# All row moments first, selection rounds ahead of the rotation, four tiles of second-batch scores in the prologue

## What was changed

The moments of all eight groups are taken in turn 0 and their inverse roots in three calls instead of eight, with the loads of all rows issued ahead of the tables of the rotation. In each turn VectorE's third slot now stands before the rotation's products. The plan of the first batch ends at 1.02 of the turns instead of 1.25. The index operands of batch 1 are loaded in turn 6 instead of turn 7, and the eight chunks of its tiles 0 to 3 are scored in turn 7, two a slot, so that beside batch 0 only its other 16 chunks are left.

```diff
--- before.py
+++ after.py
@@ -85,7 +85,6 @@
 NTURN = 6
 NEXT_TURNS = {41: 0, 43: 1}
 TURNS = {0: (2, 3), 1: (4, 5)}
-FIRST_AT = {0: range(0, 1), 1: range(1, 3), 2: range(3, EARLY)}
 AHEAD = [c for c, chunk in enumerate(CHUNKS) if chunk[0] < 4]
 BEHIND = [c for c, chunk in enumerate(CHUNKS) if chunk[0] >= 4]
 
@@ -103,10 +102,6 @@
     wide = [span(k)[1] for k in range(NSTEP)]
     done = [sum(wide[:k + 1]) / sum(wide) for k in range(NSTEP)]
     start = windows(0.0, 0.955)
-    chunks_at = [[] for _ in range(NSTEP)]
-    for c, aim in enumerate(chunk_times(start, 0.02)):
-        if aim >= 0.0:
-            chunks_at[max(len(FIRST_AT), next(k for k in range(NSTEP) if done[k] >= aim))].append(c)
     events = {}
     todo = [(done[k + 1] if k + 1 < NSTEP else 2.0, "norm", n) for n, k in enumerate(GROUP_END)]
     todo += [(done[GROUP_END[n - 1] - 1] if n else -1.0, "max", n) for n in range(NGRP)]
@@ -115,7 +110,7 @@
         p = max([x for x in range(PAIRS) if start[x] <= when], default=0)
         r = int(ROUNDS * max(when - start[p], 0) / (start[p + 1] - start[p]))
         events.setdefault((p, min(ROUNDS, r)), []).append((what, n))
-    return chunks_at, events
+    return events
 
 
 
@@ -125,7 +120,7 @@
 HEADS_FROM = 4
 
 
-FIRST_END = 1.25
+FIRST_END = 1.02
 
 
 def plan_first():
@@ -143,7 +138,7 @@
     return chunks_at, rounds_at
 
 
-CHUNKS_AT, EVENTS = plan_batch()
+EVENTS = plan_batch()
 
 
 def laid_out(chunks, first, last):
@@ -166,16 +161,14 @@
 def chunks_of(b, k):
 
 
-    if b == 0:
-        out = [(1, c) for c in [*FIRST_AT.get(k, []), *CHUNKS_AT[k]]]
-    else:
-        out = [(b + 1, c) for c in BEHIND_AT[k]]
+    out = [(b + 1, c) for c in BEHIND_AT[k]]
     if b + 2 < B:
         out += [(b + 2, c) for c in AHEAD_AT[k]]
     return out
 
 
 FIRST_CHUNKS, FIRST_ROUNDS = plan_first()
+SECOND_AT = {SLOTS * (2 * B - 1 - FIRST) + x: AHEAD[at:at + 2] for x, at in enumerate(range(0, len(AHEAD), 2))}
 QK_DMAS = 2 * 2 * len(Q_RUNS)
 BOUND_DMAS = 2 * 2
 INDEX_DMAS = 2
@@ -391,7 +384,7 @@
         w = sb("w", [P, NW], F32)
         cos = sb("cos", [P, S], F32)
         sin = sb("sin", [P, S], F32)
-        power = sb("power", [P, NT], F32)
+        power = sb("power", [P, NA, NT], F32)
         same_head = sb("same_head", [P, P], F32)
         gram = sb("gram", [P, 2, P], F32)
         gram_sq = sb("gram_sq", [P, 2, P], F32)
@@ -399,11 +392,11 @@
         head_sum = sb("head_sum", [P, 2], F32)
         head_product = sb("head_product", [P, 1], F32)
         xs = sb("xs", [P, NA, NT, D], F32)
-        stats = sb("stats", [P, NT, 6], F32)
-        mv = sb("mv", [P, 2, NT, 2], F32)
-        rstd = sb("rstd", [P, 2, NT], F32)
-        shift = sb("shift", [P, 2, NT], F32)
-        var = sb("var", [P, 2, NT], F32)
+        stats = sb("stats", [P, NA, NT, 6], F32)
+        mv = sb("mv", [P, NA, NT, 2], F32)
+        rstd = sb("rstd", [P, NA, NT], F32)
+        shift = sb("shift", [P, NA, NT], F32)
+        var = sb("var", [P, NA, NT], F32)
         xn = sb("xn", [P, NT, D], F32)
         xT = sb("xT", [P, 3, BANK], F32)
         by_cos = sb("by_cos", [P, 2, BANK], F32)
@@ -456,6 +449,7 @@
 
 
 
+        NORMED = (range(0, 1), range(1, 2), range(2, NA))
         NHEAD, NINDEX = 4, 5
         SPLIT = ["q", "k", "iq0", "iq1", "ik"]
         BANK_OF = {"iq0": 5, "iq1": 0, "ik": 5}
@@ -488,16 +482,15 @@
             sp.dma_start(ident[:], t["ident"]).then_inc(s_id, 16)
             sp.dma_start(w[:], t["w"]).then_inc(s_w, 16)
             sp.dma_start(same_head[:], t["same_head"]).then_inc(s_same, 16)
-            load(1)
+            for n in range(1, NA):
+                load(n)
             sp.dma_start(cos[:], t["cos"]).then_inc(s_tab, 16)
             sp.dma_start(sin[:], t["sin"]).then_inc(s_tab, 16)
             sp.dma_start(identb[:], t["identb"]).then_inc(s_tab, 16)
-            for n in range(2, NA):
-                load(n)
             for m in range(NA + 1):
                 if m < NA:
                     store_index(m)
-                if m == NA - 1:
+                if m == NA - 2:
 
                     sp.wait_ge(s_st[1], 16 * 2)
                     sp.wait_ge(sel.s_dots, NCHUNK)
@@ -525,18 +518,17 @@
                     for p, r in FIRST_ROUNDS[slot(m, q)]:
                         sel.select(dve, picks, 0, p, r)
 
-            def moments(n):
-                x = xs[:, n]
+            def collect(n):
+
                 dve.wait_ge(s_x[n], 16)
-                dve.wait_ge(s_var, n)
                 for j in range(NT):
-                    chain.mark(nc.vector.bn_stats(stats[:, j], x[:, j]))
+                    chain.mark(nc.vector.bn_stats(stats[:, n, j], xs[:, n, j]))
+
+            def moments(group):
                 chain.wait()
-                if n >= 2:
-
-                    dve.wait_ge(s_rstd, n - 1)
-                for j in range(NT):
-                    last = nc.vector.bn_aggr(mv[:, n % 2, j], stats[:, j])
+                for n in NORMED[group]:
+                    for j in range(NT):
+                        last = nc.vector.bn_aggr(mv[:, n, j], stats[:, n, j])
                 last.then_inc(s_var, 1)
 
             def rope(n, a):
@@ -589,28 +581,35 @@
                 chain.link(nc.vector.tensor_scalar(bound["row"][:], bound["row"][:], bound["value"][:, 3:4], None, ALU.add))
 
             nc.vector.memset(q_op[:], 0.0).then_inc(s_init, 1)
+            collect(0)
             moments(0)
+            collect(1)
             moments(1)
             for m in range(NA + 1):
-                if m + 2 < NA:
-                    moments(m + 2)
                 if m == 0:
                     mask_gram()
+                    collect(2)
+                    collect(3)
                     sum_rows()
+                    collect(4)
+                    collect(5)
                     multiply_heads()
+                    collect(6)
+                    collect(7)
+                    moments(2)
                 if m == 1:
                     largest_head()
                 if m == 2:
                     bound_row()
                 fill(m, 0)
                 fill(m, 1)
+                fill(m, 2)
                 if m:
                     if m == 1:
                         nc.vector.memset(k_op[:], 1.0).then_inc(s_init, 1)
                         dve.wait_ge(s_tab, 48)
                     rope(m - 1, 0)
                     rope(m - 1, 1)
-                fill(m, 2)
                 fill(m, 3)
 
             for p, r in FIRST_ROUNDS[-1]:
@@ -625,15 +624,17 @@
                         act.wait_ge(s_v, 2 * m)
                     for c in FIRST_CHUNKS[slot(m, q)]:
                         sel.keep_positive(act, 0, c)
+                    for c in SECOND_AT.get(slot(m, q), ()):
+                        sel.keep_positive(act, 1, c)
 
             def normalise(n):
 
-                act.wait_ge(s_rstd, n + 1)
+                act.wait_ge(s_rstd, min(n, 2) + 1)
                 if n:
                     act.wait_ge(s_t, n)
                 for j in range(NT):
-                    last = nc.scalar.activation(xn[:, j], xs[:, n, j], ACT.Identity, bias=shift[:, n % 2, j:j + 1],
-                                                scale=rstd[:, n % 2, j:j + 1])
+                    last = nc.scalar.activation(xn[:, j], xs[:, n, j], ACT.Identity, bias=shift[:, n, j:j + 1],
+                                                scale=rstd[:, n, j:j + 1])
                 last.then_inc(s_xn, 1)
 
             def turned(n):
@@ -705,18 +706,20 @@
                 if slot(m, q) is not None:
                     for c in FIRST_CHUNKS[slot(m, q)]:
                         sel.combine(pool, chain, 0, c)
-
-            def rstd_of(n):
+                    if slot(m, q) == min(SECOND_AT):
+                        sel.begin_combine(chain, 1)
+                    for c in SECOND_AT.get(slot(m, q), ()):
+                        sel.combine(pool, chain, 1, c)
+
+            def rstd_of(group):
 
                 roots.restart()
-                pool.wait_ge(s_var, n + 1)
-                if n >= 2:
-                    pool.wait_ge(s_xn, n - 1)
-                e = n % 2
-                roots.link(nc.gpsimd.tensor_scalar(shift[:, e], mv[:, e, :, 0], -1.0, None, ALU.mult))
-                roots.link(nc.gpsimd.tensor_scalar(var[:, e], mv[:, e, :, 1], EPS, None, ALU.add))
-                roots.link(nc.gpsimd.tensor_tensor(rstd[:, e], var[:, e], power[:], ALU.pow))
-                nc.gpsimd.tensor_tensor(shift[:, e], shift[:, e], rstd[:, e], ALU.mult).then_inc(s_rstd, 1)
+                pool.wait_ge(s_var, group + 1)
+                n = slice(NORMED[group].start, NORMED[group].stop)
+                roots.link(nc.gpsimd.tensor_scalar(shift[:, n], mv[:, n, :, 0], -1.0, None, ALU.mult))
+                roots.link(nc.gpsimd.tensor_scalar(var[:, n], mv[:, n, :, 1], EPS, None, ALU.add))
+                roots.link(nc.gpsimd.tensor_tensor(rstd[:, n], var[:, n], power[:, n], ALU.pow))
```

(10 more changed lines are left out.)

## The computation

```python
h = layernorm(x)                                  # x: 4 x 1024 x 128
Q, K, V = split(h @ qkv_w.T)                      # 16 heads of 8
Q, K = rope(Q), rope(K)
iq, ik, iw = h @ iq_w.T, h @ ik_w.T, h @ iw_w.T   # 4 index heads of 64; one key; 4 weights
index_scores = sum(relu(iq . ik) * iw, over the 4 index heads)      # 1024 x 1024 a batch
top_mask = the 64 largest causal index_scores of each row
attn = softmax(Q K / sqrt(8) where top_mask, else hidden)
x = x + (attn @ V) @ wo_w.T
x = x + gelu(layernorm(x) @ w1 + b1) @ w2 + b2
```

## Where the time went without the edit

| | before |
|---|---|
| median of 3 runs | 757.59 us |
| profiled execution, its own time | 758.49 us |
| span of its profile | 756.6 us |
| granted TensorE clock, mean | 0.921 |

### Its profile

One profiled execution on the slowest core, in us unless ns is written; L12 is line 12 of the kernel. 1 busy time (PEld: TensorE's weight loads), 2 busy tenths in 40 slices (PEclk: granted clock), 3 DMA queues, 4 the chain that ended last, 5 costly groups with the idle time before them and its releaser, 6 DMA issues. The chain is left out here.

```text
span 756.6 us, 16059 instructions
## 1 busy us (share of the span) xinstructions
PE 608.7 (80%) x6060; PEld 245.8 (32%) x6060; DVE 479.6 (63%) x1128; ACT 496.7 (66%) x764; POOL 326.2 (43%) x431
## 2 busy tenths in 40 slices
PE   4787788800787998988988898998998898869996
PEld 2333333300322232232322323222223222247774
DVE  4668776799166889669798786798992000043441
ACT  3576766520566886878787687887888888724432
POOL 2378776750499672547672554866000000010110
PEclk9988888965789999999999899999999999959999
DMA  7022143551001235330318214123128420022210
GB/s 203 1 84 84 48 139 113 146 181 42 3 0 40 46 77 92 85 88 26 86 26 138 59 33 113 30 57 78 46 51 177 108 69 19 2 85 66 80 49 29
DMA packets 32415, 54.86 MB, mean 73 GB/s; under 512 B 3120, under 2 KB 22608, under 8 KB 29264
## 3 DMA queue, kind: packets, MB, share of 16 engines
q1 hardware_dynamic: 31760, 51.72, 26.7%
q0 software_dynamic: 576, 2.10, 0.9%
HBM read 38.57 MB, written 15.20 MB: 71 GB/s over the span
## 5 line engine op out<-in xcount | busy, mean ns | idle before, releaser
L1183 ACT ACTIVATE probs<-ps_s 128x1024 f32<-128x1024 f32 (+3 forms) x352 | 268.2, 818 | 37.6 <-PE ps_s L1069 35.9
L351 DVE MATCH_REPLACE8 index<-best,index 128x256 f32<-128x256 f32 (+7 forms) x256 | 188.0, 741 | 0.0
L348 DVE MAX8 best<-index 128x8 f32<-128x256 f32 (+7 forms) x256 | 180.4, 746 | 10.7 <-DVEq L206 10.7
L1085 PE MATMUL ps_o<-probs,v_op 128*9 128x512 f32 (+3 forms) x1536 | 163.2, 498 | 5.8 <-ACT out_t L1190 5.4
L1065 PE MATMUL ps_s<-hidden_t,identb 64*64 64x512 bf16 (+3 forms) x1408 | 121.8, 344 | 31.0 <-ACT probs L1183 26.9
L268 PE MATMUL dots_ps<-idx 64*128 64x512 f32 (+3 forms) x384 | 95.3, 575 | 38.4 <-ACT relu L279 33.1
L1069 PE MATMUL ps_s<-q_op,k_op 51*64 51x512 bf16 (+3 forms) x1408 | 117.4, 331 | 0.0
L279 ACT ACTIVATE relu<-dots_ps 128x1024 f32<-128x1024 f32 (+3 forms) x96 | 78.0, 812 | 54.2 <-PE dots_ps L268 43.0
L327 POOL TENSOR_TENSOR index<-index,relu 128x512 f32<-128x512 f32 (+3 forms) x108 | 109.0, 1009 | 9.0
L1065 PEld LDWEIGHTS ps_s<-hidden_t,identb 64*64 64x64 bf16 x1408 | 41.0, 106 | 153.1 <-ACT probs L1183 93.0
L1300 DVE RECIPROCAL recip<-ps_t 128x16 f32<-128x16 f32 x32 | 8.2, 255 | 128.5 <-PE ps_t L1100 119.4
(11 more groups left out here) (98 smaller groups left out, 703.9 us busy)
## 6 DMA issues: line engine op xcount, KB each, us to landing
q_op<-q_parts SPq DMA_DIRECT2D x32, 192.0 KB
k_op<-k_parts SPq DMA_DIRECT2D x32, 192.0 KB
index_rows<-kept SPq DMA_DIRECT2D x6, 768.0 KB, 4.3
q_op<-q_parts SPq DMA_DIRECT2D x32, 128.0 KB
k_op<-k_parts SPq DMA_DIRECT2D x32, 128.0 KB
q_parts<-parts SPq DMA_DIRECT2D x8, 384.0 KB, 2.7
k_parts<-parts SPq DMA_DIRECT2D x8, 384.0 KB, 2.6
idx<-index_rows SPq DMA_DIRECT2D x6, 512.0 KB, 7.3
```

The lines of the kernel that those rows point to most:

```text
L348: chain.mark(nc.vector.max(self.best[:, e], scores))
L351: chain.mark(nc.vector.match_replace(scores, self.best[:, e], scores, TAKEN))
L1085: last = nc.tensor.matmul(ps_o[VW * hl:VW * hl + DK + 1, t0 - BANK * g:BANK], v_op[:, b % 2, j, HL * hg + hl, :], probs[:, k % PB, hl, 0:w ...
L1183: nc.scalar.activation(probs[:, k % PB, 2 * p:2 * p + 2, 0:wd], pair_banks[(2 * k + p) % banks][:, :, 0:wd], ACT.Exp, scale=LOGIT_SCALE).t ...
```

## Timing with the edit

The edit cost 1.4% of the run time.

The changed kernel takes 766.6 us, the median of four runs (763.24 to 770.74), against 757.1 us before, now the median of four runs too (754.69 to 760.89): a ratio of 1.0144, 95% interval 1.0102 to 1.0186. It is slower by 1.4%, where 742 us had been forecast. The profiled execution took 765.91 us, its span is 764.1 us.

A forecast was written before the change was run, and what follows sets the result against it. It took the prologue's end, where VectorE works alone while TensorE idles, and batch 0, bounded by TensorE, to decide: 757.6 - 8 (prologue) - 8 (batch 0) = about 742 us, range 731 to 754 us.

The forecast's parts named there:

- a prologue of 180 us: End of the prologue: block ends near 180 us in place of 188.4, 8 us gained of a possible 17.
- Four of the five rounds behind the last rotation move into turns in which VectorE idles waiting for projections, so VectorE alone ends 17.5 us earlier.: Prologue's end: five rounds of 4.37 us ran there alone; four spread over earlier turns end VectorE some 17.5 us earlier.
- The moments and roots in turn 0 shorten each later turn little.: Prologue, turn 0: taking the eight moments and roots there shortens each later turn little; no size given.
- GpSimd's 20 us of scores in turn 7 take back part of the tail's gain.: Turn 7: 16 scalings and 12 additions, nearer 20 us, stand between last rotations, leaving 8 us of a possible 17.
- The path named behind the last rotation: Prologue's end: rotation to store of its low parts takes 7.9 us, about 3 us more to land.
- The denser plan of the first batch shortens the tail.: Behind the last rotation: the new plan leaves one round and the masks, 5.6 us, in place of five rounds.
- Batch 0 gains 8 us.: Batch 0's first steps: eight chunks fewer at 0.8 us of TensorE, 6.6 us, plus perhaps 1 to 2 us late start.
- The strongest way to the other side: GpSimd's turn 7 scores and denser plan stretch turns, batch 0's gain is lost: 760 us; slower by over 1%: chance 0.05.
- Its first half: Prologue: stretched turns cost what the tail gives back, so the block ends at 190 us as before or later.
- the second half: Batch 0: with ScalarE and TensorE held by full ReLU buffers, its gain is lost as well, giving 760 us.

## Review

### Why the prediction was wrong

The prediction was 742 us, faster; measured were 766.6 us, 1.4% slower. The main cause is the order of VectorE's instructions in the prologue: the change puts the third slot of selection rounds ahead of the rotation's products, and the first round of a pair of row tiles has to wait for GpSimd's sums of scores. Those waits were 7.3 us in turn 1 (with a 6.9 us fill behind it that used to run in that time) and 9.8 us in turn 2. With the slot put back alone the kernel took 749.7 us, 17.0 us less (2.1 percentage points by the ratios to the kernel before, 16 us). The second cause is the one root over six groups: with the moments and roots of group 2 taken alone it took 758.6 us, 8.0 us less (0.8 percentage points, 6 us). Both together gave 737.3 us, 2.2% faster than before. That this lies in the range forecast (731 to 754 us) does not bear the forecast out: half of its gain was to come from a prologue of 180 us, and that prologue still took 188.2 us, as before the change.

- *Four of the five rounds behind the last rotation move into turns in which VectorE idles waiting for projections, so VectorE alone ends 17.5 us earlier.* This step failed. It counted VectorE's idle time, and not what stands in front of what. A selection round is ready only when GpSimd has summed its scores; a rotation is ready when TensorE has projected. VectorE takes its instructions in order, so a round that isn't ready holds a rotation that is. The row that shows it is a round's MAX8 with 9.81 us of idle time before it and the rotation's product only behind it; GpSimd's last operation on its scores ended 0.22 us before it began. By the Trainium skill, "PSUM — Partial Sum Buffer", section "Engine vs sequencer instructions", the queues of ScalarE, VectorE and GpSimd are strictly first in, first out; the trace agrees, as the 6.88 us fill of k_op, which waits for no score, ran only behind the 7.25 us wait. In a chain that comes back on itself (rotation, split on ScalarE and GpSimd, ScalarE's next ReLU, TensorE's next scores, GpSimd's sums, next round) no later turn makes up for it: 25.5 us late in turn 2 were 38.0 us in turn 8. Nor would the 17.5 us have come without these waits: with the slot behind the rotation, the roots split and GpSimd's new scores left out of turn 7, the prologue ended at 181.0 us, only 7.9 us earlier than before, as its last products still came 5.2 us later than before and two rounds were left behind them.
- *The moments and roots in turn 0 shorten each later turn little.* This missed a cost of 6 to 8 us (9.9 us at the prologue's end). The change joins six small operations to one that needs all their inputs and takes 4.19 us in place of 1.04, on the path of the first group that needs it, whose normalisation went from 20.4 to 30.7 us.
- *GpSimd's 20 us of scores in turn 7 take back part of the tail's gain.* The mechanism held, and the size nearly: with the scores beside batch 0 again, in the kernel with the two causes removed, the prologue ended 7.3 us earlier, where about 9 of the 17 us had been put down to them. The path named behind the last rotation held too: from GpSimd's last rotation to its last store took 8.2 us (205.6 to 213.8) where 7.9 had been read, and the next block began 2.7 us later. Only that rotation had been set at 170 to 175 us; with the order and the roots mended it still began at 178.0.
- *The denser plan of the first batch shortens the tail.* It did. In the kernel with the two causes removed, the old plan, which ends at 1.25 of the turns, took 744.4 us in place of 737.3, 7.1 us more. Behind the last rotation's products the prologue still ran 13.3 us (203.4 to 216.7) in place of 23.5 us before; the 10.1 us gained there were lost in the turns ahead.
- *Batch 0 gains 8 us.* The direction was right and the term was mis-sized: 16.6 us, and 3.8 us more in batch 1. The sum priced the eight chunks at TensorE's own time, 0.8 us each, although three engines did them in turn, with GpSimd busiest (18.5 of 20 us in the second 20 us of batch 0, where TensorE was busy 15.4). The granted clock over the first 60 us was 0.82 before and 0.91 after, but it is not the main cause: with the chunks beside batch 0 again it was 1.00 in that second 20 us in place of 0.83, and the batch took 146.2 us, no less than the 144.2 before. (In later stretches it was 0.90 and 0.96 there, against 1.00 with the chunks in turn 7; what that part costs was not separated.) In the kernel with the two causes removed, having these chunks in turn 7 makes the two batches 21.0 us shorter and the prologue 7.3 us longer (737.3 us against 749.3 us).
- *The strongest way to the other side* was named as GpSimd's scores and the denser plan stretching the turns to a prologue of 190 us and 760 us in all. Its first half came about, though mostly by other means. With the order and the roots mended, the denser plan and the scores alone still made the last products 10.3 of the 38.0 us late, nearly what the tail gave back, and the prologue took 188.2 us; the second half did not, as batch 0 kept its gain. A chance of 0.05 for slower was far too small for a change that moves waiting instructions ahead of ones on the path.

Open: how what the order costs from turn 3 on (4.4 us of the time, 6.7 us of the prologue) divides between waits of 3.5 and 4.4 us for scores and the plain length of the rounds; and what in the denser plan makes the last products 5.2 us late even without the new scores. Of batch 1's 3.8 us, 2.6 went away with the eight chunks back beside batch 0, though its own work was the same; why is not shown. Before, TensorE waited there 2.6 us for the index operands' load, and the granted clock was 0.75 in the 10 us around it; after, it waited 1.3 us and the clock was 1.00.

### What to carry to other kernels

When work is moved to fill an engine's idle time, ask of each moved instruction what it waits for, and put it behind everything on the path that may be ready sooner; the engine's busy share says nothing of this. Here one slot of such work, moved ahead of the rotation, cost 17.0 us. Joining small operations of several stages into one makes the first stage wait for the last one's input and for the joined length, so keep the first stage's own, and join only the rest. Price a piece of work that passes through several engines by the slowest of them and by the waits between them, not by its time on the busiest engine.

### What the runs showed of the hardware

GpSimd's power operation takes time by the column even when tiny: 1.04 us for 4 columns, 3.56 us for 20 and 4.19 us for 24 on 128 partitions, so about 0.157 us a column ((4.19 - 1.04) / 20) on top of some 0.4 us. An addition of 512 columns on the same engine took 1.27 us. One root over six groups therefore saves only about 2.0 us of GpSimd's time over six single ones (6 x 1.04 = 6.24), while its result comes some 3.1 us later than the first of those would, even if all inputs are there.

In batch 0 before, TensorE's granted clock fell in a stretch in which it did single chunks with idle time between them (1.7, 0.9 and 1.2 us). Windows of the kernel before, in the same columns as above:

```profile
206.00:212.00 6.00, 3.98 (x44) 1.40 (x36) 0.00 (x0) 4.57 (x8) 5.18 (x12) 1.00 0.01 3
214.00:217.30 3.30, 2.12 (x6) 0.51 (x4) 3.30 (x18) 1.02 (x1) 3.13 (x5) 0.50 0.00 0
217.30:220.50 3.20, 3.20 (x26) 0.69 (x24) 3.07 (x17) 2.91 (x3) 2.87 (x5) 0.58 0.00 0
221.00:224.00 3.00, 3.00 (x30) 0.80 (x28) 2.39 (x10) 1.73 (x2) 2.83 (x4) 1.00 0.00 0
```

A granted clock of 0.50 is the lower level (1.2 GHz); the chunk of four 64x512 matmuls in that stretch took 2.08 us, and 1.13 us at 221.1 us, where the clock was back at 1.00 (2.4 GHz). The 3.2 us of work from 217.3 us on, with no idle time in it, still ran at a mean clock of 0.58. Such idle time does not always bring the clock down: with the two causes removed and the chunks beside batch 0, TensorE did the same four chunks from 200.7 us on with 1.7, 0.9 and 1.6 us of idle time between them, at a granted clock of 1.00 throughout, and each chunk of four 64x512 matmuls took 1.13 us.
